# First two steps of a two-layer attention kernel in another order: clearing, second x, second layer's weights and their products

## The chip, the cores and the metric

The kernel runs on one core of one Trainium2 chip. Its time is the device time of one execution in microseconds (us). Five engines work in parallel, each on its own program: TensorE (PE) for matrix products and transposes, VectorE (DVE), ScalarE (ACT), GpSimd (POOL), and SyncE (SP), which here issues every DMA. They meet only through semaphores.

## What is computed

Two layers of attention over 16 batches. The first has a linear attention over the encoder context, a windowed attention over x itself, and a residual; the second attends from x to the context with rotary positions, and ends in a layer norm.

```
# first layer, per batch: x 256x128, context 64x128, 16 heads of 8
xn = rmsnorm(x, norm_w)
q = xn @ Wq;  k, v = split(ctx @ Wkv)
q_phi, k_phi = taylor_feature_map(q @ Wqf), taylor_feature_map(k @ Wkf)
linear_out = (q_phi @ (k_phi^T v)) / (q_phi . sum(k_phi) + 1e-6)
k_win, v_win = split(xn @ Wwin)
window_out = softmax(mask_window(q k_win^T / sqrt(8))) @ v_win
x = x + concat(linear_out, window_out) @ Wout
# second layer, 16 heads of 64
q = rope(x @ Wq1) / 8;  k = rope(ctx @ Wk1);  v = ctx @ Wv1
x = x + softmax(mask(q k^T)) @ v @ Wo1
out = layernorm(x, eps=1e-3) * gamma + beta
```

The kernel multiplies Wv1 by Wo1 head by head once, at its start, so that each batch needs one product with the context instead of two.

## The kernel before, in words

`run_steps` walks through 18 steps. In step s four stages work on four batches: L (load and norm) on batch s, A (projections, split into three bf16 parts hi, mid, lo) on batch s-1, B (first layer's attention) on batch s-2, C (second layer) on batch s-3. In step 2, the first with a stage B, the setup pieces W run too: they prepare the second layer's weights. Pieces P and K prepare keys and values of the context for two batches at a time.

`ORDERS` lists for each step the pieces in order. Every engine reads the same list and emits its own part of every piece, so an engine's program order is the list's order, with whatever the engine has no part in left out. An engine that waits in one piece holds everything of its own that stands behind. TensorE's results go through a ring of eight PSUM banks in the same order.

What the change touches, by piece:

- `L.load:0` issues x and the context of the next batch (L433, L434), `L.norm` squares them on ACT (L741), averages on VectorE (`ms`, L907) and takes the root on POOL (L1107); `L.xs` scales on ACT (L747).
- `A.xT` transposes (L526), `A.qk` projects, `A.rest`, `A.mid`, `A.lo` split that result (L924, L754, L928); `A.enc` projects the context, and for the first batch also prepares a weight: TensorE L550 to L554 needs constants that VectorE writes (`ones3`, `feat`), VectorE masks (`bd`, L938), ACT copies (`wkT`, L773). `A.emid`, `A.elo` split the encoder's part.
- `A.w0`, `A.w1`, `A.w2` copy hi, mid, lo to a scratch in DRAM (L395), and `A.rd` reads them back in stacked form (L464 to L473) into `qst`, `kst`, `qlin`, `klin`. There are two such sets of buffers. They are cleared once with constants: the first ahead of step 0, the second (`clear_q(1)`, `clear_k(1)`) inside `A.enc` of step 1.
- `W.t0`, `W.t1` transpose Wv1 (`ka`, L566), ACT copies the result to `pex` (L787), and `W.m0` to `W.m3` multiply it by Wo1 (`kb`, L574); ACT and VectorE split each product. `P.v0` to `P.v3` use the products and `vpair` holds their result. `W.k` and `W.q` split Wk1 and Wq1: VectorE casts, POOL subtracts (L1096). `P.k0`, `P.k1` use w1k.
- `B.s0` to `B.s3` are scores, whose maxima VectorE takes (`mx`, L982); `B.m` transposes the maxima and SP writes them into `qst` as two mask rows (L478); `B.t0` to `B.t3` are the transposed scores, which wait for that DMA. `:0` and `:1` are a batch's two halves of 128 rows.

All weights are loaded by `load_weights` behind step 0's list, in four groups; the semaphore of a group is waited for as a whole. Group 2 has Wv1, Wo1, Wout; group 3 has Wk1, Wq1 and the tables of the second layer. Group 3's first user is `W.k`.

Of the kernel before, what the change touches and what calls it, by code (L numbers as in the profile page):

```python
# [44 lines left out]
W = 64  # L45
# [50 lines left out]
def items(text):  # L96
# [4 lines left out]
    0: items("""  # L101
        L.load:0 L.norm:0 L.xs:0"""),
    1: items("""
        A.xT:0 A.qk:0 A.enc:0 A.vw:0 A.rest:0 A.w0:0 A.mid:0 A.lo:0 A.emid:0 A.elo:0 A.w1:0 A.w2:0 L.load:0
        L.norm:0 A.load:0 A.rd:0 L.xs:0"""),
    2: items("""
        W.t0:0 W.t1:0 A.xT:0 L.load:0 W.m0:0 A.enc:0 A.emid:0 W.k:0 A.qk:0 P.v0:1 W.m1:0 W.m2:0 W.m3:0
        P.v1:1 A.rest:0 A.elo:0 P.v2:1 B.s0:0 A.load:0 B.s1:0 A.mid:0 A.w1:0 B.s2:0 B.s3:0 B.s0:1 K.m:1
        B.m:0 A.w0:0 B.s1:1 B.lin0:0 B.s2:1 B.lin1:0 B.s3:1 A.lo:0 A.w2:0 B.lin2:0 P.v3:1 B.m:1 B.lin3:0
        P.k0:0 W.q:0 B.t0:0 B.t1:0 B.t2:0 A.rd:0 B.t3:0 P.k1:0 B.t0:1 B.t1:1 B.t2:1 P.t0:0 B.pv:0  # L110
        B.lpv:0 B.t3:1 K.vo:1 P.t1:0 B.o:0 B.pv:1 B.norm:0 B.cT:0 B.o:1 B.norm:1 B.op:0 L.norm:1 B.cT:1
        B.xT:0 L.xs:1 A.vw:0 B.op:1 B.xT:1"""),
    3: items("""
        A.xT:0 C.q0:0 B.s0:0 B.s1:0 B.s2:0 B.s3:0 A.enc:0 C.r0:0 C.q1:0 B.s0:1 A.emid:0 A.qk:0 B.m:0
        A.rest:0 A.w0:0 B.s1:1 C.q2:0 B.s2:1 B.s3:1 B.lin0:0 C.q3:0 L.load:0 C.s0:0 C.d0:0 B.lin1:0 B.lin2:0
# [137 lines left out]
def build(nc, x, ctx, mask, norm_w, wq, wkv, wqf, wkf, wwin, wout, w1q, w1k, w1v, w1o, gamma, beta,  # L253
          tab_ident, tab_window, tab_blocks, tab_rope, tab_rope_t, tab_sel, tab_big, tab_eps, out, scratch):
    es = ExitStack()
    with es:
# [131 lines left out]
        def _(sp):  # L388
            def load(group, dst, src):
                sp.dma_start(dst, src).then_inc(loaded[group], 16)  # L390
                n_loaded[group] += 16
# [7 lines left out]
            def load_weights(st):  # L399
                load(0, wq_s[:, :], wq)  # L400
                load(0, nw_s[:, :], norm_w.rearrange("(p a) -> p a", a=1))
                load(0, wwin_s[:, :], wwin)
                load(1, qfT[:, 0, :], wqf)
                load(1, kfT[:, 0, :], wkf)
                load(1, blocks[:, :], tab_blocks)
                load(1, wkv_s[:, :], wkv)
                load(1, window_f[:, :, :], tab_window)
                load(1, eps_col[:, :], tab_eps)
                load(2, ka[:, :, :], w1v.rearrange("c (a n) -> c a n", a=2))
                load(2, kb[:, :, :].rearrange("p a (k n) -> p (a k) n", n=D), w1o.rearrange("(k p) n -> p k n", p=128))  # L410
                load(2, wout_s[:, :, :], wout.rearrange("(k p) n -> p k n", p=128))
                load(2, big3[:, :], tab_big)
                load(3, qs[:, :, :], w1k.rearrange("c (a n) -> c a n", a=2))
                load(3, qT[:, 0:4, :].rearrange("c k t -> c (k t)"), w1q)
                for p in range(2):
                    load(3, cosk[S * p:S * p + S, :], tab_rope[0])
                    load(3, sink[S * p:S * p + S, :], tab_rope[1])
                load(3, cosT[:, :], tab_rope_t[0])
                load(3, sinT[:, :], tab_rope_t[1])
                load(3, sel[:, :], tab_sel)  # L420
                load(3, gamma_s[:, :], gamma.rearrange("(a n) -> a n", a=1).broadcast_to([128, D]))
                load(3, beta_s[:, :], beta.rearrange("(a n) -> a n", a=1).broadcast_to([128, D]))
# [65 lines left out]
                        dst = b.of(out)[:, 128 * j:128 * j + 128, :].rearrange("a t c -> t (a c)")  # L488
                        sp.dma_start(dst, yo[:, j, :]).then_inc(c_out[j], 16)

            run_steps(sp, emit, {0: load_weights})
            for j in range(NJ):
                sp.wait_ge(c_out[j], 16 * NB)

# [364 lines left out]
        def _(dve):  # L859
# [36 lines left out]
            def emit(step):  # L896
                for name, j in step.items:
# [31 lines left out]
                    if name == "A.enc":  # L929
                        if b.first:  # L930
                            dve.wait_ge(loaded[1], n_loaded[1])
                            dve.wait_ge(cleared, 1)
                            v.memset(ones3[0:3, :], 1.0).then_inc(consts, 1)
                            v.tensor_copy(qfT[:, 1:H0, :], qfT[:, 0:1, :].broadcast_to([FD, H0 - 1, HD0])).then_inc(consts, 1)
                            v.tensor_copy(kfT[:, 1:H0, :], kfT[:, 0:1, :].broadcast_to([FD, H0 - 1, HD0])).then_inc(consts, 1)
                            clear_q(1)
                            dve.wait_ge(prep_pe, 1)
                            v.tensor_tensor(out=bd[:, :], in0=r[:, 0:128], in1=blocks[:, :], op=ALU.mult).then_inc(prep_ev, 1)  # L938
                            clear_k(1)
                        dve.wait_ge(a_ehi, b.at(1, 1))  # L940
# [282 lines left out]
```

## Time and profile before

| | |
|---|---|
| time, median of 3 runs | 590.03 us (588.99 to 593.03) |
| the profiled execution's own time | 591.79 us |
| its span | 590.0 us |
| PE busy | 536.6 us (91%) |
| DVE busy | 466.8 us (79%) |
| ACT busy | 409.0 us (69%) |
| POOL busy | 273.6 us (46%) |
| DMA share of hardware queue 1 | 59.8% |

The span is the profiled part of one execution; its own time is 1.79 us longer. The shares are averages over all 18 steps. The change is in the first 50 us, where PE is busy 2.76 us of the ten from 20 to 30 us, so the rows that matter are those of that stretch and not the averages.

### The profile page before, as it was taken

What the parts mean: (1) busy time and instruction counts of PE and PEld (TensorE: products, weight loads), DVE (VectorE), ACT (ScalarE), POOL (GpSimd) and SP (SyncE); (2) the same over time, 40 slices, a digit from 0 to 9 for tenths busy, and PEclk for the clock granted to TensorE, in tenths of its full rate; (3) what the DMA queues carried; (4) which work ended last, traced back from release to release, by engine and by line L of the source; (5) the groups of instructions that cost most, each with busy time, mean ns of one, the idle gap of its engine ahead of it and who ended that gap; (6) DMA issues with size and microseconds to landing.
All of it is one profiled execution on the core that took longest, in us unless ns stands there. A gap on an engine that the chain in (4) does not pass through costs nothing.

```text
span 590.0 us, 16442 instructions
## 1 busy us (share of the span) xinstructions
PE 536.6 (91%) x6349; PEld 452.5 (77%) x6349; DVE 466.8 (79%) x1118; ACT 409.0 (69%) x953; POOL 273.6 (46%) x305
## 2 busy tenths in 40 slices
PE   2497999999999989999999999999999999998874
PEld 1375778788878878798878878797878878797863
DVE  6463787889788878879789888889689888977883
ACT  2356675969678775869678785969678786868531
POOL 2113345456454545456354545455454646535233
PEclk9999899999999999999999999999999999999978
DMA  6778459295936677294836768294916677491000
GB/s 197 153 116 122 64 118 138 65 124 128 109 50 117 109 134 111 63 139 109 109 55 114 113 124 121 63 148 112 121 31 118 109 132 103 90 122 42 1 6 13
DMA packets 151122, 59.21 MB, mean 100 GB/s; under 512 B 83334, under 2 KB 148614, under 8 KB 151046
## 3 DMA queue, kind: packets, MB, share of 16 engines
q1 hardware_dynamic: 151046, 58.17, 59.8%
q8 instruction: 51, 0.84, 0.7%
q14 instruction: 25, 0.20, 0.1%
HBM read 33.23 MB, written 16.25 MB: 84 GB/s over the span
## 4 chain that ended last, share of the span: by engine, by line
PE 53%; DVE 16%; ACT 9%; DMA 7%; SPq 5%; issue 5%; POOL 5%; POOLq 0%; ACTq 0%; DVEq 0%
PE ring L716 9%; PE ring L701 6%; DVE mx L982 5%; ACT qs L844 4%; DMA qst<-feat 4%; PE ring L708 4%; PE ring L646 4%; PE ring L633 3%; PE ring L637 3%; SPq L395 2%; PE ring L672 2%; PE ring L503 2%; ACT wt L812 2%; PE ring L505 2%; PE ring L504 2%
## 5 line engine op out<-in xcount | busy, mean ns | idle before, releaser
L1131 POOL TENSOR_TENSOR pex<-pex,rsum 128x512 f32<-128x512 f32 x64 | 65.7, 1044 | 104.9 <-DVE rsum L1051 104.9
L1121 POOL TENSOR_TENSOR qs<-qs,sinT 128x512 f32<-128x512 f32 x60 | 79.1, 1331 | 52.7 <-ACT qs L844 52.3
L844 ACT COPY qs<-ring 64x512 f32<-64x512 f32 x128 | 74.4, 582 | 38.8 <-PE ring L505 31.5
L982 DVE TENSOR_REDUCE mx<-ring 128x4 f32<-128x512 f32 x128 | 82.0, 677 | 0.1
L820 ACT ACTIVATE pt<-ring 128x512 f32<-128x512 f32 x128 | 69.1, 598 | 10.5 <-PE ring L637 9.6
L701 PEld LDWEIGHTS ring<-kbd,qT 128*128 128x128 f32 x512 | 68.2, 194 | 2.2
L701 PE MATMUL ring<-kbd,qT 128*128 128x128 f32 x512 | 68.3, 277 | 0.0
L716 PE MATMUL ring<-vo,pT 128*128 128x128 f32 x512 | 65.6, 283 | 1.0 <-ACT pT L853 1.0
L716 PEld LDWEIGHTS ring<-vo,pT 128*128 128x128 f32 x512 | 62.4, 199 | 1.8 <-issue 1.4
L1034 DVE TENSOR_REDUCE mx<-ring 128x8 f32<-128x512 f32 x64 | 43.8, 685 | 19.3 <-PE ring L701 18.7
L633 PE MATMUL ring<-ident_b,window 128*128 128x512 bf16 x128 | 48.8, 382 | 10.4 <-DMA qst<-feat 10.0
L613 PEld LDWEIGHTS ring<-kst,qst 112*128 112x128 bf16 x512 | 39.6, 97 | 15.7
L637 PEld LDWEIGHTS ring<-qst,kst 114*128 114x128 bf16 x512 | 39.5, 97 | 15.6
L1014 DVE TENSOR_TENSOR qT<-ring,cosT 128x512 f32<-128x512 f32 x64 | 43.1, 682 | 9.4 <-ACT qs L844 9.2
L613 PE MATMUL ring<-kst,qst 112*128 112x128 bf16 x512 | 49.6, 218 | 0.0
L637 PE MATMUL ring<-qst,kst 114*128 114x128 bf16 x512 | 49.5, 218 | 0.0
L610 PE MATMUL ring<-window,ident_b 128*128 128x512 bf16 x128 | 49.1, 383 | 0.3 <-DMA kst<-stack 0.3
L853 ACT COPY pT<-ring 128x512 f32<-128x512 f32 x64 | 36.3, 589 | 18.2 <-PE ring L708 16.4
L849 ACT ACTIVATE pex<-pex 128x512 f32<-128x512 f32 x64 | 40.6, 634 | 11.9 <-DVE pex L1041 11.7
L1041 DVE TENSOR_TENSOR pex<-ring,mx 128x512 f32<-128x512 f32 x64 | 44.0, 687 | 1.7
L1125 POOL TENSOR_TENSOR qT<-qT,qs 128x512 f32<-128x512 f32 x30 | 40.5, 1350 | 7.1 <-DVE qT L1014 3.9
L1048 DVE TENSOR_REDUCE lsum<-pex 128x8 f32<-128x512 f32 x64 | 42.3, 661 | 1.4 <-ACT pex L849 1.4
(162 smaller groups left out, 1347.9 us busy)
## 6 DMA issues: line engine op xcount, KB each, us to landing
vo<-vpair SPq DMA_DIRECT2D x32, 256.0 KB, 4.7
qst<-stack SPq DMA_DIRECT2D x32, 192.0 KB, 6.2
kst<-stack SPq DMA_DIRECT2D x16, 384.0 KB, 9.0
qlin<-stack SPq DMA_DIRECT2D x32, 192.0 KB, 6.4
kst<-stack SPq DMA_DIRECT2D x16, 288.0 KB, 6.1
stack<-hi SPq DMA_DIRECT2D x16, 240.0 KB, 2.4
stack<-hi SPq DMA_DIRECT2D x16, 192.0 KB, 2.3
stack<-mid SPq DMA_DIRECT2D x16, 160.0 KB, 3.5
```

The lines of the kernel that those rows point to most:

```text
L610: mm(r, ident_b[:, :], window[:, j, :, :].broadcast_to([128, 4, 128]), start=True, stop=False)
L613: last = mm(r[:, 128 * k:128 * k + 128], qst[p][0:KS, h, j, :, :].rearrange("r e t -> r (e t)"), kst[p][0:KS, h, 128 * j:128 * j + 128], s ...
L633: mm(r, window[:, j, 0, :], ident_b[:, :].rearrange("k (a t) -> k a t", a=1).broadcast_to([128, 4, 128]), start=True, stop=False)
L637: last = mm(r[:, 128 * k:128 * k + 128], kst[p][0:KT, h, 128 * j:128 * j + 128], qst[p][0:KT, h, j, :, :].rearrange("r e t -> r (e t)"), s ...
L701: last = mm(r[:, 128 * k:128 * k + 128], qT[:, 4 * i + k, 128 * j:128 * j + 128], kbd[p][:, 4 * i + k, :], start=False, stop=k == 3)
L716: last = mm(r[:, 0:128], pT[:, k // 4, k % 4, :], vo[p][:, k, :], start=k == 0, stop=k == PAIRS - 1)
L820: nc.scalar.activation(pt[:, j, 4 * g:4 * g + 4, :].rearrange("r h t -> r (h t)"), r, ACT.Exp, scale=float(HD0) ** -0.5).then_inc(ring_dra ...
L844: last = cp(qs[64 * e:64 * e + 64, n % 2, :], r[64 - 64 * e:128 - 64 * e, :])
L982: v.tensor_reduce(out=mx[:, j, 4 * g:4 * g + 4], in_=r.rearrange("t (h r) -> t h r", r=128), axis=AX.X, op=ALU.max).then_inc(ring_drained[ ...
L1041: v.tensor_tensor(out=pex[:, i, :].rearrange("t (h s) -> t h s", s=S), in0=ring[:, bank, :].rearrange("t (h s) -> t h s", s=S), in1=top, o ...
L1121: g.tensor_tensor(out=part, in0=part, in1=sin, op=ALU.mult).then_inc(c_qp, 1)
L1131: g.tensor_tensor(out=pex[:, i, :].rearrange("t (h s) -> t h s", s=S), in0=pex[:, i, :].rearrange("t (h s) -> t h s", s=S), in1=rs, op=ALU ...
```

## The change

Step 1's list is reordered: `A.rest` and `A.mid` come ahead of `A.enc`, the load of the next x comes ahead of the copies, `A.vw` goes nearly to the end. Step 2's list is reordered: `W.m0` to `W.m3` come around `A.xT`, in front; `A.qk` ahead of `A.enc`; `W.k` between `B.m:0` and `B.s1:1`; the `P.v` pieces later. `clear_k(1)` moves from inside `A.enc` to behind `A.elo`. Group 3 of the loads moves from `load_weights`, behind step 0, to `load_late`, behind step 1.

```diff
     1: items("""
-        A.xT:0 A.qk:0 A.enc:0 A.vw:0 A.rest:0 A.w0:0 A.mid:0 A.lo:0 A.emid:0 A.elo:0 A.w1:0 A.w2:0 L.load:0
-        L.norm:0 A.load:0 A.rd:0 L.xs:0"""),
+        A.xT:0 A.qk:0 A.rest:0 A.mid:0 A.enc:0 L.load:0 A.w0:0 A.lo:0 A.emid:0 A.elo:0 A.w1:0 A.w2:0 L.norm:0
+        A.vw:0 A.load:0 A.rd:0 L.xs:0"""),
     2: items("""
-        W.t0:0 W.t1:0 A.xT:0 L.load:0 W.m0:0 A.enc:0 A.emid:0 W.k:0 A.qk:0 P.v0:1 W.m1:0 W.m2:0 W.m3:0
-        P.v1:1 A.rest:0 A.elo:0 P.v2:1 B.s0:0 A.load:0 B.s1:0 A.mid:0 A.w1:0 B.s2:0 B.s3:0 B.s0:1 K.m:1
-        B.m:0 A.w0:0 B.s1:1 B.lin0:0 B.s2:1 B.lin1:0 B.s3:1 A.lo:0 A.w2:0 B.lin2:0 P.v3:1 B.m:1 B.lin3:0
...
+        W.t0:0 W.t1:0 W.m0:0 W.m1:0 A.xT:0 W.m2:0 W.m3:0 L.load:0 A.qk:0 A.enc:0 A.emid:0 A.rest:0 A.elo:0
+        B.s0:0 B.s1:0 A.load:0 A.mid:0 A.w0:0 A.w1:0 B.s2:0 B.s3:0 P.v0:1 B.s0:1 K.m:1 B.m:0 W.k:0 B.s1:1 B.lin0:0
+        P.v1:1 B.s2:1 B.lin1:0 B.s3:1 A.lo:0 A.w2:0 B.lin2:0 P.v2:1 P.v3:1 B.m:1 B.lin3:0 P.k0:0 W.q:0 B.t0:0 B.t1:0
...
                 load(2, big3[:, :], tab_big)
+
+            def load_late(st):
                 load(3, qs[:, :, :], w1k.rearrange("c (a n) -> c a n", a=2))
...
-            run_steps(sp, emit, {0: load_weights})
+            run_steps(sp, emit, {0: load_weights, 1: load_late})
...
                             v.tensor_tensor(out=bd[:, :], in0=r[:, 0:128], in1=blocks[:, :], op=ALU.mult).then_inc(prep_ev, 1)
-                            clear_k(1)
...
                         v.tensor_tensor(out=lo[:, EN], in0=erest[:, :], in1=mid[:, EN], op=ALU.subtract).then_inc(a_elo, 1)
+                        if b.first:
+                            clear_k(1)
```

The changed file's line numbers are one to two higher than before's from `load_late` on (and one lower inside SP's helpers); the instructions are the same.

On VectorE, in step 1, these rows stand in a row before: the clearing of the second `qst`, `bd` (written as `wt`), the rest of the clearing, then the splits and the mean of batch 1.

```order
L869 MEMSET qst 128x2048
L938 TENSOR_TENSOR wt<-ring,wt 128x128
L874 MEMSET kst 128x2048
L875 MEMSET qlin 128x1024
L876 MEMSET klin 128x512
L942 TENSOR_TENSOR erest<-ring,hi 128x64
L944 CAST ident_b<-ident 128x128
L945 CAST window<-wt 128x256
L924 TENSOR_TENSOR rest<-ring,hi 128x512
L928 TENSOR_TENSOR lo<-rest,mid 128x512
L948 TENSOR_TENSOR lo<-erest,mid 128x64
L907 TENSOR_SCALAR ms<-ssq 128x2
```

And in the changed kernel:

```order
L870 MEMSET qst 128x2048
L939 TENSOR_TENSOR wt<-ring,wt 128x128
L942 TENSOR_TENSOR erest<-ring,hi 128x64
L944 CAST ident_b<-ident 128x128
L945 CAST window<-wt 128x256
L929 TENSOR_TENSOR lo<-rest,mid 128x512
L948 TENSOR_TENSOR lo<-erest,mid 128x64
L875 MEMSET kst 128x2048
L876 MEMSET qlin 128x1024
L877 MEMSET klin 128x512
L908 TENSOR_SCALAR ms<-ssq 128x2
```

The three memsets moved from ahead of the splits to behind them; they now stand directly in front of batch 1's mean. `rest` (L925) moved further up, ahead of the constants that precede the first row.

On TensorE, at the start of step 2, before: the transposes of Wv1, those of batch 1 (`xs`, `ca`), one product W.m0, the encoder's projection, and A.qk.

```order
L566 MATMUL ring<-ident,ka 128x128 x8
L526 MATMUL ring<-ident,xs 128x128 x2
L527 MATMUL ring<-ident,ca 128x64
L574 MATMUL ring<-kb,pex 128x128 x4
L558 MATMUL ring<-ctxT,wkf_s 128x64
L559 MATMUL ring<-wkv_s,ctxT 128x128
L503 MATMUL ring<-xnU,wq_r 128x256
```

In the changed kernel:

```order
L567 MATMUL ring<-ident,ka 128x128 x8
L575 MATMUL ring<-kb,pex 128x128 x8
L527 MATMUL ring<-ident,xs 128x128 x2
L528 MATMUL ring<-ident,ca 128x64
L575 MATMUL ring<-kb,pex 128x128 x8
L504 MATMUL ring<-xnU,wq_r 128x256
```

Two products now stand ahead of batch 1's transposes and two directly behind them.

On SP, where step 1 ends and step 2 begins, the changed kernel has the eleven loads of group 3 behind the last read-back (`klin`) and ahead of the loads for batch 2:

```order
L474 DMA klin<-stack_1 48x8x64
L389 DMA qs<-in_L_xattn_Wk 128x1024
L389 DMA qT<-in_L_xattn_Wq 128x1024
L389 DMA cosk<-tab_rope 64x128
L389 DMA sink<-tab_rope 64x128
L389 DMA cosk<-tab_rope 64x128
L389 DMA sink<-tab_rope 64x128
L389 DMA cosT<-tab_rope_t 128x256
L389 DMA sinT<-tab_rope_t 128x256
L389 DMA sel<-tab_sel 128x2
L389 DMA gamma_s<-in_L_xattn_ln_gamma 128x128
L389 DMA beta_s<-in_L_xattn_ln_beta 128x128
```

Before, that place was this, with the eleven loads some twenty rows further up, ahead of the first copy of `hi`:

```order
L472 DMA qlin<-stack_0 48x8x256
L473 DMA klin<-stack_1 48x8x64
L433 DMA xa<-in_x 128x2x128
L434 DMA ca<-in_ctx 64x128
L439 DMA xr<-in_x 128x2x128
```

## Rows read from the trace of the kernel before

**Rows 1.** Table of stretches, one microsecond: busy per engine, granted clock, DMA
```profile
core 0: us, PE busy (x) PEld busy (x) DVE busy (x) ACT busy (x) POOL busy (x), PEclk, DMA share, GB/s
60.00:61.00 1.00, 1.00 (x6) 0.92 (x4) 0.60 (x2) 0.59 (x4) 0.00 (x0) 0.50 1.26 111
```

**Rows 2.** Chain of work that ended last: start us, us, what
```profile
22.04 2.57 DMA ca<-in_ctx
...
25.50 0.18 DVE ms L907
...
27.24 0.69 PE ring L526 x2
...
28.22 1.81 PE ring L574 x8
...
49.40 0.38 PE ring L633
```

**Rows 3.** Timeline, step 1: start us, us, engine, line, operation, idle before
```profile
12.63 0.59 ACT L751 CAST hi<-ring 128x512 bf16<-128x512 f32 x1 [4.18 <-PE ring L505]
...
13.76 0.29 DVE L938 TENSOR_TENSOR wt<-ring,wt 128x128 f32<-128x128 f32 x1
...
14.42 1.76 DVE L874 MEMSET kst<- 128x2048 f32 x1 [0.38 <-issue]
...
17.28 0.21 ACT L781 CAST hi<-ring 128x64 bf16<-128x64 f32 x1
17.32 0.48 DVE L876 MEMSET klin<- 128x512 uint32 x1
...
20.22 0.22 DVE L948 TENSOR_TENSOR lo<-erest,mid 128x64 bf16<-128x64 f32 x1
```

**Rows 4.** Timeline, SP's issues of DMAs, first 43 us
```profile
8.66 0.35 SPq L390 DMA_DIRECT2D qs<-in_L_xattn_Wk  x1
...
14.02 0.43 SPq L390 DMA_DIRECT2D beta_s<-in_L_xattn_ln_beta  x1
...
24.30 0.68 SPq L464 DMA_DIRECT2D qst<-stack  x1
...
32.07 0.62 SPq L473 DMA_DIRECT2D klin<-stack  x1
...
32.79 0.92 SPq L433 DMA_DIRECT2D xa<-in_x  x1
...
35.77 0.47 SPq L444 DMA_DIRECT2D mrow_u<-in_mask_BxS_bf  x1
...
42.51 1.96 SPq L478 DMA_DIRECT2D qst<-feat  x2
```

**Rows 5.** DMA issues from 26.8 to 29.6 us: count, KB, us to landing
```profile
kst<-stack SPq DMA_DIRECT2D x1, 384.0 KB, 8.3
```

**Rows 6.** Groups by line, TensorE, 27 to 34.5 us, then 35 to 38.4 us
```profile
L574 PE MATMUL ring<-kb,pex 64*128 64x128 f32 x12 | 3.2, 440 | 0.0
...
L574 PE MATMUL ring<-kb,pex 64*128 64x128 f32 x20 | 2.1, 285 | 0.0
```

**Rows 7.** Timeline, step 2
```profile
32.06 0.68 DVE L863 CAST w1k_r<-qs 128x1024 fp32r<-128x1024 f32 x1
...
32.89 2.35 POOL L1096 TENSOR_TENSOR w1k_r<-qs,w1k_r 128x1024 fp32r<-128x1024 f32 x1 [4.30 <-DVE w1k_r L863]
...
38.98 3.08 DVE L982 TENSOR_REDUCE mx<-ring 128x4 f32<-128x512 f32 x5
...
43.63 0.48 PE L503 MATMUL ring<-wvo_r,ctxU 128*128 128x512 f32 x1
...
44.96 0.47 PE L503 MATMUL ring<-w1k_r,ctxU 128*128 128x512 f32 x1
...
48.04 0.40 PE L505 MATMUL ring<-w1k_r,ctxL 128*128 128x512 f32 x1
```

**Rows 8.** Waits of TensorE over the span: total us, times, longest
```profile
PE ring L646 <- issue: 2.7, 1, 2.7
```

More of the change, by code:

```diff
@@ L103 @@
     1: items("""
-        A.xT:0 A.qk:0 A.enc:0 A.vw:0 A.rest:0 A.w0:0 A.mid:0 A.lo:0 A.emid:0 A.elo:0 A.w1:0 A.w2:0 L.load:0
-        L.norm:0 A.load:0 A.rd:0 L.xs:0"""),
+        A.xT:0 A.qk:0 A.rest:0 A.mid:0 A.enc:0 L.load:0 A.w0:0 A.lo:0 A.emid:0 A.elo:0 A.w1:0 A.w2:0 L.norm:0
+        A.vw:0 A.load:0 A.rd:0 L.xs:0"""),
     2: items("""
-        W.t0:0 W.t1:0 A.xT:0 L.load:0 W.m0:0 A.enc:0 A.emid:0 W.k:0 A.qk:0 P.v0:1 W.m1:0 W.m2:0 W.m3:0
-        P.v1:1 A.rest:0 A.elo:0 P.v2:1 B.s0:0 A.load:0 B.s1:0 A.mid:0 A.w1:0 B.s2:0 B.s3:0 B.s0:1 K.m:1
-        B.m:0 A.w0:0 B.s1:1 B.lin0:0 B.s2:1 B.lin1:0 B.s3:1 A.lo:0 A.w2:0 B.lin2:0 P.v3:1 B.m:1 B.lin3:0
-        P.k0:0 W.q:0 B.t0:0 B.t1:0 B.t2:0 A.rd:0 B.t3:0 P.k1:0 B.t0:1 B.t1:1 B.t2:1 P.t0:0 B.pv:0
-        B.lpv:0 B.t3:1 K.vo:1 P.t1:0 B.o:0 B.pv:1 B.norm:0 B.cT:0 B.o:1 B.norm:1 B.op:0 L.norm:1 B.cT:1
-        B.xT:0 L.xs:1 A.vw:0 B.op:1 B.xT:1"""),
+        W.t0:0 W.t1:0 W.m0:0 W.m1:0 A.xT:0 W.m2:0 W.m3:0 L.load:0 A.qk:0 A.enc:0 A.emid:0 A.rest:0 A.elo:0
+        B.s0:0 B.s1:0 A.load:0 A.mid:0 A.w0:0 A.w1:0 B.s2:0 B.s3:0 P.v0:1 B.s0:1 K.m:1 B.m:0 W.k:0 B.s1:1 B.lin0:0
+        P.v1:1 B.s2:1 B.lin1:0 B.s3:1 A.lo:0 A.w2:0 B.lin2:0 P.v2:1 P.v3:1 B.m:1 B.lin3:0 P.k0:0 W.q:0 B.t0:0 B.t1:0
+        B.t2:0 A.rd:0 B.t3:0 P.k1:0 B.t0:1 B.t1:1 B.t2:1 P.t0:0 B.pv:0 B.lpv:0 B.t3:1 K.vo:1 P.t1:0
+        B.o:0 B.pv:1 B.norm:0 B.cT:0 B.o:1 B.norm:1 B.op:0 L.norm:1 B.cT:1 B.xT:0 L.xs:1 A.vw:0 B.op:1 B.xT:1"""),
     3: items("""
```

## The prediction

> **What bounds the kernel now.** I first read the table of stretches, then the chain of work that ended last in order of time, then the timeline of the first 60 us engine by engine, because the change touches only the steps before the steady loop. One execution spans 590.0 us. The last three columns of the stretch table are granted clock, DMA share and GB/s; the granted clock is 0.50 from 60 to 61 us [rows 1], the lower of TensorE's two levels. That is the tail of a hole that I come back to.
>
> The chain [rows 2] shows who holds the start. TensorE stands still until the second x has come (its ctx lands 2.57 us after 22.04), then ACT squares, VectorE's mean `ms` at 25.50, and only at 27.24 the transposes of batch 1. From there the chain is TensorE up to 38.3, VectorE's maxima, the mask rows `qst<-feat` by DMA, and TensorE again from 49.40. So a microsecond that step 2 loses ahead of 49.40 is lost whole: after it the chain is TensorE down to the loop, whose order is unchanged.
>
> **Step 1 on VectorE.** Before, VectorE cleared `kst`, `qlin`, `klin` of the second buffer from 14.42 to 17.80, and the last `lo` ended at 20.44 [rows 3]. The change lets it wait for `hi` (ended 13.22) and do `rest` (0.69, the same form as one row of 0.68 below, taken as 0.7), to 14.0, and only then the constants and the clearing of `qst`. The first encoder product needs these constants and that clearing, so `bd`, which stood at 13.76, comes 2.9 later, at 16.7. From the start of `bd` to the end of the encoder's `hi` took 17.49 - 13.76 = 3.73 [rows 3]: now 20.4. Then come erest, two casts and both `lo`: in the trace of before erest to the end of `lo` takes 1.2 us without the wait for ACT; the last `lo` ends at 21.7 instead of 20.44. `clear_k(1)`, 3.38 us from start to end [rows 3] and 0.4 of start-up, follows in the same queue: 21.7 + 3.8 = 25.5. Behind it stands `ms` of batch 1: 25.5, and it stood at 25.50 [rows 2].
>
> So the second x lands some ten microseconds sooner, and nothing starts sooner: its place as the last releaser is taken by the clearing. ACT's copies of the transposed weights (pex) stand behind L.xs in ACT's order, so they do not move either, and **the weights' products do not fall into the idle stretch**: TensorE's wait from 20 to 27 stays. I count 0 for both.
>
> The Trainium skill says, on its page "TensorE: Matmul & The Clock Gate" (section "Architectural detail"), that ACT and DVE are strict FIFO; by that rule, as by the order above, an x that is early cannot pass a memset.
>
> **SP in step 1.** The copies of `hi`, `mid`, `lo` for the encoder wait for 20.4 instead of 17.5. Six issues of about 0.45 then end near 22.9 (before: 21.5), but the 0.97 for the second x and ctx is already spent. Mask and xr add 1.65, so A.rd starts at 24.55 where it was 24.30 [rows 4]: +0.25. Its last kst took 8.3 us to land from its issue at 26.84 [rows 5], so B.s0 can start at 35.4; before it started at 38.3 and was not waiting for that.
>
> **Step 2 up to the maxima.** TensorE had done the batch-1 transposes first (27.24) and W.m0 behind them. Now W.m0 and W.m1 stand first. W.m0 took 1.81 for eight matmuls [rows 2]. The same form ran at a mean of 440 ns between 27 and 34.5 us and at 285 ns after 35 [rows 6]: the engine works at its lower level of 1.2 GHz until about 34.6, after its long wait, and at 2.4 GHz after. So W.m0 and W.m1 take 27.85 + 3.6 = 31.5 and A.xT of batch 1 ends at 32.5 instead of 28.2: +4.3. W.m2 takes to 34.3. Behind it lie W.m3, A.qk and A.enc, in their turn 0.9 + 0.75 + 0.55 at the upper level and about 1.8 + 1.3 + 1.15 at the lower. ACT and VectorE then need 1.75 (hi, vbd, erest, rest, elo) until the first maximum. Bounds: upper level from 34.6, first maximum M at 38.3; lower level up to 38, M at 40.3. Before, M was 38.98 [rows 7]. I take the middle, M = 39.3. The three P.v products that had been done before M are still owed.
>
> **From M to the second half's transposed scores.** Two P.v are added on TensorE ahead of B.m:1 (P.v0 fits into its wait for the maxima). One costs three passes; from L503 at 43.63 [rows 7] to the end it is 0.7. So P.k0, which stood at M + 5.98 (44.96 - 38.98 [rows 7]), now stands at M + 7.4, and B.t0 of the second half, at 49.40 = M + 10.4 before, by TensorE's own work at M + 10.9, since from P.k0's start to P.k1's end, 44.96 to 48.44 [rows 7], is 3.5: 50.2. VectorE gets the 0.68 cast of w1k inside the maxima [rows 7], and ACT two vpair copies ahead of mT; both end at M + 8.0, under TensorE's time. Pool's 2.35 of w1k's rest [rows 7] ends at M + 6.6: hidden under P.k0's M + 7.4, with 0.8 to spare, as long as the weights are there.
>
> **SP in step 2, where the later loads cost.** Moved are eleven loads. They took SP from 8.66 to 14.45, 5.8 us [rows 4], while nobody waited for SP. Now they are issued behind the last klin of A.rd (32.69 before [rows 4], now 32.95), when the queues are full: there the five loads of 32.79 to 36.24 took 0.69 each [rows 4]. The bounds for eleven are 5.8, as before, and 9.9 at xa's rate of 0.92 less a little; at 0.69 it is 7.6. I take 7.0, nearer to the five rows that ran in the same stretch: 40.0. Queued behind these on SP: xa, ca, xr and two masks (2.6, to 42.6), four stack copies (2.0, to 44.6), and B.m:0, which was issued at 42.51 [rows 4] and now at 44.6. That took 2.0 for two and some 2.5 to land; I take 3.2: 47.8. B.t0 to B.t3 of the first half and P.k1 take 2.7 behind it (the first starts 0.8 after P.k0, of the 3.5 above): the second half starts at 50.5 instead of 49.40, +1.1. With 5.8 for the eleven it is 49.3, with 9.9 it is 53.4.
>
> **The sum**: 0 (x and products in step 1), and for step 2 the later of 50.2 (TensorE, M = 39.3; 49.2 to 51.2) and 50.5 (SP; 49.3 to 53.4), against 49.40: +1.1. I add 0.1 for A.rd of batch 1, which starts later but has several us of slack: **+1.2 us**. The profiled execution took 591.79, so this sum is 593.0 for its like; the three runs shown have a median of 590.03, 1.76 less. I forecast the median's like: 590.03 + 1.2 = **591.2**.
>
> **Rivals.** (a) *The late weights block VectorE.* The cast of w1k waits for all eleven loads and stands in front of three maxima, `lo` and mT. I have them landed by 43.5, some 1 us after VectorE gets there. That 43.5 is an estimate: the last issued near 39.5, and half of kst's 8.3 [rows 5] since the readback is nearly done by then. For the rival: qlin and klin stand behind that kst, and the loads behind them. Against: the loads are long rows, not the readback's short ones. It decides from 44.0 on, and then each us is one: with 9.9 us of issue, landing at 47, the cost is 4 us: 594.0. The Trainium skill's page "DMA: Bandwidth & Descriptors" (section on queues, rings and completion order) says that on each SDMA engine descriptors are consumed in ring order. By that rule the weights stay behind the whole readback, which is this rival.
>
> (b) *Faster: the hole closes.* TensorE stood still for 2.7 us inside B.pv of the second half with no releaser named [rows 8], and then ran at half speed, 0.50 [rows 1],. By the same table that lasts some 3.3 us (an estimate from this row and its neighbours), of which half would fall away. If what TensorE lacks there comes at a fixed time while the engine arrives 1.2 later, up to 2.7 + 1.6 = 4.3 falls away: 590.03 + 1.2 - 4.3 = 586.9. Against: the readback of batch 1 fills the DMA engines in that stretch and moves along with the work. It decides when the hole is under 1.5.
>
> (c) *The lower clock lasts through all four products and A.qk*, and SP is slow: M = 40.3, TensorE 51.2, SP 53.4 at worst; middle 52.6, +3.2: 593.2.
>
> (d) *Nothing measurable*: SP issues at 0.53, M = 38.3; 49.3 and 49.2 against 49.40: -0.1, 589.9.
>
> **How the numbers follow.** Forecast with its own range of 589.9 to 592.6 (it takes in d): 0.55. (a) 0.15, (b) 0.13, (c) 0.12, others 0.05. The range 588.0 to 594.0 holds the forecast, (c), the milder part of (a) and of (b), and leaves about 0.18 out. A difference under about 1%, 5.9 us, is what a measurement of this kernel can hardly tell from no change; no case above reaches it alone. Faster by over 1% would need (b) and gains of another kind: 0.03. Slower by over 1% would need (a) and (c) together: 0.05. Within 1%: 0.92.
>
> **What would show it.** In the profile of the changed kernel: ctx of batch 1 lands near 12, and yet `ms` stands at 25.5 behind the clearing, L526's second pair of transposes at 31.5 and not at 27; products of the weights in front at over 400 ns; A.rd at 24.5; the first maximum between 38.3 and 40.3; B.m:0's issue near 44.6, with eleven loads ahead of it from 33 on; the second half's B.t0 near 50.5. I am wrong if TensorE's wait before 27 shrinks, if the cast of w1k waits several us for DMA, or if the hole near 56 is gone.

## The result, and the profile after

The changed kernel took 592.69 us (median of 20 runs, 590.28 to 596.43), the kernel before, run beside it, 589.32 (median of 20, 587.29 to 596.44). The ratio is 1.0055, 95% interval 1.0037 to 1.0074: 3.2 us slower, 2.2 to 4.4. I had forecast 1.2 us slower, 591.2 with a range of 588.0 to 594.0. The result lies in that range and on the side that I had named, but the difference is 2 us more than the sum gave; the absolute number comes closer only because I had started from 590.03 for the kernel before, 0.7 above its median here. I had also written that under 1% could hardly be told from no change; with 20 runs each, 0.55% could.

The page's head for the changed kernel:

```profile
span 591.1 us, 16443 instructions
PE 539.5 (91%) x6349; PEld 454.6 (77%) x6349; DVE 466.7 (79%) x1118; ACT 408.4 (69%) x953; POOL 274.0 (46%) x305
PEclk9999899999999999999999999999999999999976
```

This execution took 592.86 us by itself. The averages are nearly those of before (PE busy 91%, DVE 79%), so the rest is read from the first 70 us. The start of step 1 on VectorE, timeline of the changed kernel (start us, us, engine, line, operation, idle before and what ended it), which answers to [rows 3]:

```profile
13.24 0.69 DVE L925 TENSOR_TENSOR rest<-ring,hi 128x512 f32<-128x512 f32 x1 [2.22 <-ACT hi L752]
...
16.45 0.22 DVE L939 TENSOR_TENSOR wt<-ring,wt 128x128 f32<-128x128 f32 x1
20.13 0.22 DVE L942 TENSOR_TENSOR erest<-ring,hi 128x64 f32<-128x64 f32 x1 [3.47 <-ACT hi L782]
...
21.80 1.76 DVE L875 MEMSET kst<- 128x2048 f32 x1 [0.37 <-issue]
...
25.10 0.10 DVE L908 TENSOR_SCALAR ms<-ssq 128x2 f32<-128x2 f32 x1
```

`bd` (written as `wt`) came at 16.45, the clearing behind the last `lo`, and `ms` at 25.10, where it had been 25.50 [rows 2]. VectorE stood idle for 3.47 us ahead of `erest`, about as long as the clearing that had filled that place before (3.38). So x came early and nothing gained by it.

TensorE from there, same view, which answers to [rows 2, 6]:

```profile
27.37 3.78 PE L575 MATMUL ring<-kb,pex 64*128 64x128 f32 x16 [5.41 <-ACT pex L788]
31.08 0.69 PE L527 MATMUL ring<-ident,xs 128*128 128x128 f32 x2
...
31.70 3.78 PE L575 MATMUL ring<-kb,pex 64*128 64x128 f32 x16
...
39.84 0.63 PE L614 MATMUL ring<-kst,qst 112*128 112x128 bf16 x4
40.27 0.59 PE L611 MATMUL ring<-window,ident_b 128*128 128x512 bf16 x1
40.69 0.39 PE L614 MATMUL ring<-kst,qst 112*128 112x128 bf16 x4
```

The transposes of batch 1 moved from 27.24 to 31.08, behind two products. Scores that stood 0.22 us apart in the kernel before at that place stand 0.43 apart here until 40.69.

The chain of work that ended last, in the changed kernel (start us, us, what), which answers to the second part of [rows 2]:

```profile
32.46 0.62 SPq L389
...
38.34 5.69 DMA beta_s<-in_L_xattn_ln_beta
...
44.05 0.69 DVE w1k_r L864
44.74 1.79 DVE mx L984 x3
46.54 1.30 DVE lo L929
...
47.85 0.34 SPq L394
...
48.71 0.67 SPq L479
...
49.43 1.77 DMA qst<-feat
...
51.33 0.38 PE ring L634
```

Before, this stretch ran over the maxima and SP to TensorE at 49.40 [rows 2]. Now the eleven late loads lead it: the last lands at 44.03, the cast of w1k follows at once, and then three maxima, `lo`, its write and the mask. TensorE begins the second half's transposed scores at 51.33. I use this mark, the first L633 (L634) that waits for the mask of the second half, for all runs below.

VectorE and GpSimd at that place, timeline of the changed kernel, which answers to [rows 7]:

```profile
39.51 2.47 DVE L984 TENSOR_REDUCE mx<-ring 128x4 f32<-128x512 f32 x4
42.31 0.69 DVE L984 TENSOR_REDUCE mx<-ring 128x4 f32<-128x512 f32 x1 [0.33 <-PE ring L614]
...
44.05 0.69 DVE L864 CAST w1k_r<-qs 128x1024 fp32r<-128x1024 f32 x1 [0.69 <-DMA beta_s<-in_L_xattn_ln_beta]
...
44.89 2.39 POOL L1098 TENSOR_TENSOR w1k_r<-qs,w1k_r 128x1024 fp32r<-128x1024 f32 x1 [16.78 <-DVE w1k_r L864]
...
46.46 1.37 DVE L929 TENSOR_TENSOR lo<-rest,mid 128x512 bf16<-128x512 f32 x1
```

The subtraction `lo` took 1.37 us; in the kernel before the same form took half of that (timeline of the kernel before):

```profile
44.31 0.68 DVE L928 TENSOR_TENSOR lo<-rest,mid 128x512 bf16<-128x512 f32 x1
```

Counted from the first maximum to the end of `lo`, it was 38.98 to 44.99 before, 6.01, and is 39.51 to 47.84, 8.33. The 2.3 more are, but for 0.1, the cast (0.69), its wait for the loads (0.69), `lo` (0.69 more) and a wait for TensorE's scores (0.33).

The hole of [rows 8], a stretch in which TensorE stands still with no releaser named, is still there, in the table of TensorE's waits:

```profile
PE ring L647 <- issue: 1.9, 1, 1.9
```

### The profile page after: what moved, and what is told of

The parts are those of the page before. It is cut to its first block, busy times and chain, and to the rows that moved or that the text cites. A ratio compares the mean times of both kernels' runs of the same rounds, so it can differ in the third digit from the quotient of the medians.

```text
span 591.1 us, 16443 instructions
## 1 busy us (share of the span) xinstructions
PE 539.5 (91%) x6349; PEld 454.6 (77%) x6349; DVE 466.7 (79%) x1118; ACT 408.4 (69%) x953; POOL 274.0 (46%) x305
## 4 chain that ended last, share of the span: by engine, by line
PE 60%; DVE 13%; ACT 8%; DMA 5%; SPq 5%; POOL 5%; issue 4%; POOLq 0%; ACTq 0%; DVEq 0%
PE ring L717 9%; PE ring L702 7%; PE ring L709 5%; DMA qst<-feat 4%; PE ring L647 4%; ACT qs L845 4%; PE ring L634 4%; PE ring L638 4%; DVE mx L984 3%; PE ring L504 3%; PE ring L673 3%; PE ring L506 3%; PE ring L505 3%; ACT wt L813 2%; PE ring L611 2%
## 5 line engine op out<-in xcount | busy, mean ns | idle before, releaser
L845 ACT COPY qs<-ring 64x512 f32<-64x512 f32 x128 | 74.3, 581 | 39.3 <-PE ring L506 31.8
L821 ACT ACTIVATE pt<-ring 128x512 f32<-128x512 f32 x128 | 69.1, 597 | 10.9 <-PE ring L638 9.9
L634 PE MATMUL ring<-ident_b,window 128*128 128x512 bf16 x128 | 48.8, 382 | 10.0 <-DMA qst<-feat 9.4
L614 PEld LDWEIGHTS ring<-kst,qst 112*128 112x128 bf16 x512 | 40.3, 99 | 16.3 <-issue 1.1
L638 PEld LDWEIGHTS ring<-qst,kst 114*128 114x128 bf16 x512 | 39.5, 97 | 15.6
```

The lines of the kernel that those rows point to most:

```text
L614: last = mm(r[:, 128 * k:128 * k + 128], qst[p][0:KS, h, j, :, :].rearrange("r e t -> r (e t)"), kst[p][0:KS, h, 128 * j:128 * j + 128], s ...
L634: mm(r, window[:, j, 0, :], ident_b[:, :].rearrange("k (a t) -> k a t", a=1).broadcast_to([128, 4, 128]), start=True, stop=False)
L638: last = mm(r[:, 128 * k:128 * k + 128], kst[p][0:KT, h, 128 * j:128 * j + 128], qst[p][0:KT, h, j, :, :].rearrange("r e t -> r (e t)"), s ...
L821: nc.scalar.activation(pt[:, j, 4 * g:4 * g + 4, :].rearrange("r h t -> r (h t)"), r, ACT.Exp, scale=float(HD0) ** -0.5).then_inc(ring_dra ...
L845: last = cp(qs[64 * e:64 * e + 64, n % 2, :], r[64 - 64 * e:128 - 64 * e, :])
```

## The experiments

All times are in us. "Mark" is the start of the second half's B.t0 in each run's own profiled execution, "M" the first maximum of step 2, "first xT" the start of batch 1's transposes. The last column is the ratio to the kernel before, run on the same chip, with its 95% interval.

| run | ms | first xT | M | mark | ratio |
|---|---|---|---|---|---|
| before | 25.50 | 27.24 | 38.98 | 49.40 | |
| before_again | 25.12 | 26.85 | 38.90 | 48.98 | 0.9995 (0.9974 to 1.0016) |
| after | 25.10 | 31.08 | 39.51 | 51.33 | 1.0055 (1.0037 to 1.0074) |
| after_again | 25.09 | 31.08 | 39.50 | 51.37 | 1.0043 (1.0016 to 1.0070) |
| loads_early | 25.09 | 31.08 | 39.51 | 50.25 | 1.0038 (1.0010 to 1.0067) |
| lo_first | 25.10 | 31.09 | 39.52 | 50.72 | 1.0019 (0.9999 to 1.0039) |
| clear_back | 21.55 | 27.75 | 36.30 | 52.58 | 1.0037 (1.0015 to 1.0059) |
| old_products | 25.10 | 26.77 | 38.34 | 48.58 | 0.9984 (0.9961 to 1.0007) |
| clear_back_old2 | 21.55 | 23.43 | 36.07 | 45.81 | 0.9953 (0.9922 to 0.9985) |
| x_early | 20.38 | 22.1 | 35.87 | 45.70 | 0.9964 (0.9936 to 0.9993) |
| pool_clear | 22.04 | 23.77 | 36.86 | 47.07 | 0.9946 (0.9915 to 0.9976) |
| pool_clear_late | 20.56 | 22.3 | 35.04 | 45.20 | 0.9935 (0.9900 to 0.9970) |

**Both kernels again.** The yardstick for all others: the changed kernel and the kernel before, unedited.

> The changed kernel once more, for the spread between executions. Theory 1 (the cost arises ahead of the steady loop only): the first product of the second layer (C.q0 of batch 0) starts at 66.1 to 66.2 us again, as in the profile after, against 64.80 before, and the ratio to before is near 1.003 (+1.4 us). Rival (the two profiled executions do not show it all; a second place costs 1 to 2 us more): ratio 1.005 or over, and this profile differs from the first one at a place behind 66 us.

> The kernel before once more, for the spread. Its first profiled execution took 591.79, 2.5 us above the median of 589.3 over twenty runs. Theory 1: C.q0 starts at 64.8 again and the ratio is 1.000 within 0.003. Rival (TensorE's hole of 2.7 us near 56 us with the low clock behind it is in some executions only, and in fewer of before's than of the changed kernel's): the hole is under 1.5 us here, C.q0 starts near 63, and the time is near 589.

The changed kernel is slower again, by 2.5 us (0.9 to 4.1). The marks repeat within 0.04 us in the changed kernel and within 0.4 in the kernel before; their distance is 51.35 less 49.19 (means of two), 2.16 us. What lies behind the mark repeats less well. The first product of the second layer (C.q0), which I had expected at 66.1 and 64.8 again, came at 64.90 and 63.79, 1.25 and 1.01 us sooner than in the first profile of its kernel; and the first output's last step on GpSimd came 44.6 and 45.9 us behind the mark in the two profiles of the changed kernel, 45.9 and 46.5 in the two of the kernel before.

**loads_early: the eleven loads back behind step 0.**

```
-            run_steps(sp, emit, {0: load_weights, 1: load_late})
+            run_steps(sp, emit, {0: load_all})
```

> The changed kernel with the second layer's weights (group 3) asked for where they were before, behind step 0; all else stays changed. Theory 1 (the eleven late loads are the larger part): VectorE's cast of w1k starts at about 43.3 without a wait for DMA (44.05 in the profile after), B.m:0 is issued by SP at 43.4 (44.28), C.q0 starts about 1.0 earlier, at 65.2, and the time falls by 1.0 us against the changed kernel. Rival (the order of the products is the larger part): C.q0 stays within 0.3 of 66.15.

The mark fell from 51.35 to 50.25. The cast began at 42.96 without a wait and the first mask was issued at 43.06 (44.28 in the changed kernel). The chain ahead of the mask no longer has one of the loads in it (same columns as above):

```profile
46.28 0.24 PE ring L510
...
46.55 0.59 ACT vpair L811
47.13 0.15 ACT feat L821
...
47.31 0.06 DVE feat L992
```

So the loads cost 1.1 us at the mark, and what is left, TensorE's `P.v` products, ACT's copy of them and the mask's `feat` behind it, costs as much again over the kernel before. The ratio, 1.0038, can't be told from the changed kernel's 1.0043: the 1.1 us are seen at the mark and not in the medians.

**clear_back: the clearing back to its old place in A.enc**, all else as in the changed kernel.

```
                             v.tensor_tensor(out=bd[:, :], ...)
+                            clear_k(1)
...
                         v.tensor_tensor(out=lo[:, EN], ...)
-                        if b.first:
-                            clear_k(1)
```

> The changed kernel with one edit undone: the clearing of the second kst, qlin and klin stands inside A.enc again, where VectorE waits 3.47 us for ACT in the changed kernel. Theory 1: the mean of batch 1 (ms) moves from 25.1 to 21.5, TensorE's first product of the weights from 27.4 to 23.9, its wait from 5.4 to 2.0; but the cast of w1k still waits for the last of the eleven late loads (landed 44.0), so the second half's B.t0 stays between 50.5 and 51.4 and the time falls by under 1 us. Rival (the late start of batch 1 is what costs; the late loads do not): the second half's B.t0 comes at 48 or earlier and the time falls by 3 us against the changed kernel.

VectorE now clears while it would wait for ACT, and `ms` follows `lo` at once (timeline of clear_back, VectorE):

```profile
17.05 1.76 DVE L875 MEMSET kst<- 128x2048 f32 x1 [0.38 <-issue]
...
21.37 0.20 DVE L949 TENSOR_TENSOR lo<-erest,mid 128x64 bf16<-128x64 f32 x1
21.55 0.17 DVE L908 TENSOR_SCALAR ms<-ssq 128x2 f32<-128x2 f32 x1
```

`ms` came 3.55 us sooner and M 3.2 sooner, and yet the mark came later than in the changed kernel, at 52.58, behind the 50.5 to 51.4 that I had expected. The cast waited 2.19 us for the loads, to 44.26, and now TensorE was what waited (timeline of clear_back, TensorE):

```profile
47.71 0.77 PE L504 MATMUL ring<-w1k_r,ctxU 128*128 128x512 f32 x1 [0.31 <-POOL w1k_r L1097]
48.27 0.63 PE L505 MATMUL ring<-w1k_r,ctxU 128*128 128x512 f32 x1
```

Its table of stretches, with the granted clock third from the end:

```profile
50.00:51.00 1.00, 1.00 (x8) 0.73 (x7) 1.00 (x4) 0.60 (x1) 0.13 (x1) 0.50 0.05 8
51.00:52.00 1.00, 1.00 (x12) 0.74 (x11) 0.39 (x1) 0.90 (x2) 1.00 (x1) 1.00 0.16 26
```

The late loads set a fixed time: in all four profiles that have them the last one landed between 43.9 and 44.3. Whoever comes earlier waits longer, and TensorE, which had stood still several times between 44.5 and 47.7, was granted 0.50 until 51. So the late loads hide what the clearing costs: its place mended alone gave nothing at the mark, nor in the median. The run with both mended and step 2's new order kept was not made.

**old_products: loads early, and step 2 in the order of before but for `A.qk`**, which stays ahead of `A.enc`.

```
-        W.t0:0 W.t1:0 W.m0:0 W.m1:0 A.xT:0 W.m2:0 W.m3:0 L.load:0 A.qk:0 A.enc:0 A.emid:0 A.rest:0 A.elo:0
...
+        W.t0:0 W.t1:0 A.xT:0 L.load:0 W.m0:0 A.qk:0 A.enc:0 A.emid:0 W.k:0 P.v0:1 W.m1:0 W.m2:0 W.m3:0
...
```

> The changed kernel with the loads early and step 2's old list, except that A.qk stays ahead of A.enc. Theory 1: what is left of the cost with the loads early (the second half's B.t0 at 50.25 there, 49.2 before) is the order of step 2; here it comes at 48.7 to 49.2, M (first maximum) at 38.6 to 39.0, and the ratio to before is 1.000 within 0.002. Rival (step 1's new list costs it): it stays at 50.

The mark is at 48.58, 1.67 below loads_early and 0.6 below the kernel before, at a ratio of 0.9984, which can't be told from 1. So step 1 as the change has it (with `A.qk` ahead) costs nothing, and the order of step 2 costs 1.67 at the mark. 1.17 of them lie ahead of M (39.51 against 38.34). In the ratios the order of step 2 is 3.2 us, from 1.0038 to 0.9984, with some 2 us of doubt either way (an estimate from the two intervals).

**clear_back_old2: all three undone** (late loads, order of step 2, place of the clearing), so that of the change only step 1's list is left and `A.qk`'s place in step 2. It ran twice.

> As old_products, and the clearing back inside A.enc: of the change only step 1's new list remains, with the second x asked for ahead of the copies. Theory 1: the second x becomes a gain only now, since nothing stands between it and its mean: ms at 21.5, batch 1's transposes at 23.7 (27.2 before), first maximum near 35.5, bounded by the kst read-back landing near 35; the second half's B.t0 near 46, time 3.2 us below before, ratio 0.9945. Rival (the read-back through DRAM holds the start, so the x is no gain): first maximum at 38 or later, ratio 1.000.

> clear_back_old2 once more in five rounds, for an interval: the profile of its first run has B.t0:1 at 45.81, 3.4 us under the 49.2 of the kernel before, and its ratio was 0.9953 (0.9922 to 0.9985), which is 2.8 us. If time at B.t0:1 comes through to the end: ratio 0.993 to 0.996. If the loop gives it back: 0.997 to 1.000.

Marks at 45.81 and 45.94, 3.3 us below the kernel before; ratios 0.9953 and 0.9965 (0.9939 to 0.9991), 2.8 and 2.1 us faster. This is the gain that an early x can give: `ms` from 25.1 to 21.5, and 2.8 us at the mark against old_products, which differs in the clearing's place alone. In the first of the two the chain then goes over the read-back (same columns):

```profile
26.53 8.77 DMA kst<-stack
...
35.43 0.38 PE ring L616
```

**x_early: the same, with x asked for ahead of the eleven loads, the splits behind `A.enc`, `A.vw` last.**

```
     1: items("""
+        A.xT:0 A.qk:0 L.load:0 A.enc:0 A.rest:0 A.w0:0 A.mid:0 A.emid:0 A.lo:0 A.elo:0 L.norm:0 A.w1:0 A.w2:0
+        A.load:0 A.rd:0 L.xs:0 A.vw:0"""),
...
+                        if step.number == 1:
+                            load_late(st)
```

> The part of the changed kernel that the diff announces but does not get: x of the second layer asked for ahead of the eleven loads, clearing of the second set in VectorE as in the kernel before, mask splits behind A.enc, A.vw at the end of the first step, and the second step in the order of before with A.qk ahead of A.enc. Theory: the first step ends when x, the stack's read-back and the clearing allow; in clear_back_old2 the mean square came at 21.5 and the read-back was held by SP's queue. Expected the mean square at 20.7 to 21.6, the first transposes of xT at 22.4 to 23.7, the first maximum at 34.9 to 36.1, B.t0:1 at 44.7 to 45.9 and a ratio of 0.991 to 0.996. Rival: the loads land later for having been asked for behind x, and w1k's cast waits as in the changed kernel: B.t0:1 at 46.5 or later and a ratio of 0.996 or more.

`ms` came at 20.38, 1.2 ahead of clear_back_old2, M 0.2 and the mark 0.1 ahead of its first run, and the ratio is the same within its interval. TensorE was busy without a pause from 23.98, when the first product began, to 34.9, and `rest` at 34.48 and the first scores at 35.22 stand behind the products W.m1 to W.m3 (24 in 3.52) and two `P.v`: TensorE's work, a good part of it at the slow rate, had taken the place of x. The mark was inside what I expected, the ratio at the edge between theory and rival (0.996).

**pool_clear: GpSimd clears the second set instead of VectorE**, over x_early's lists.

```
-                            clear_q(1)
...
-                            clear_k(1)
...
+                for part, value in ((qst[1]..., 0.0), (kst[1]..., twice), (qlin[1]..., 0.0), (klin[1]..., 0.0)):
+                    pool.wait_ge(stacks_cleared, n)
+                    g.memset(part, value).then_inc(stacks_cleared, 1)
```

> A version meant to beat both: GpSimd, idle from 8.6 to 25 us, clears the whole second set of buffers; the second x is asked for ahead of group 3, which goes early; A.enc ahead of A.rest as before; step 2's old list with A.qk first. Theory 1: ms at 20.5, batch 1's transposes at 22.2, A.rd issued from 22 (24.3 before), kst landing at 32.8, first maximum at 34, second half's B.t0 near 44.5: 4.7 us below before, ratio 0.992. Rival (GpSimd's memsets slow VectorE down while both write): VectorE's rows in that stretch are up to twice as long and the gain is under 2 us.

The ratio is 0.9946, which can't be told from x_early's 0.9964, and the mark is 1.4 later than in x_early (47.07 against 45.70; I had expected 44.5 and a ratio of 0.992). The rival that I had named came true in one row, but the gain is over its 2 us (timeline of pool_clear, GpSimd and VectorE):

```profile
8.50 3.52 POOL L1159 MEMSET qst<- 128x4096 bf16 x1
...
9.95 0.21 DVE L871 CAST ctxU<-ring 128x64 fp32r<-128x64 f32 x1
10.08 2.08 DVE L871 CAST xnU<-xnT 128x256 fp32r<-128x256 f32 x1
12.07 1.83 POOL L1159 MEMSET kst<- 128x2048 f32 x1
12.08 0.20 DVE L923 TENSOR_TENSOR ctxL<-ring,ctxU 128x64 fp32r<-128x64 f32 x1
12.21 0.41 DVE L925 TENSOR_TENSOR xnL<-xnT,xnU 128x256 fp32r<-128x256 f32 x1
```

The cast of xnU, 0.28 us in the changed kernel, took 2.08, and ended 0.14 us behind GpSimd's memset (8.50 + 3.52 = 12.02). The subtraction `xnL` took 0.41 beside the next memset, as in the changed kernel: not every instruction is drawn out.

**pool_clear_late: GpSimd waits with its memsets until VectorE has split xn.**

```
                 pool.wait_ge(stacks_cleared, 4)
+                pool.wait_ge(a_xnT, 1)
```

> pool_clear with GpSimd's first memset of the second set held back until VectorE has split xn (A.xT). Theory: in pool_clear VectorE's cast of xnU took 2.08 us (10.08 to 12.16) instead of 0.28 because GpSimd's memset of qst ran from 8.50 to 12.02 beside it. Held back: the cast takes 0.28 to 0.35 us again, the products of A.qk begin at 10.9 to 11.1 instead of 12.77. What VectorE does after, beside the memsets, is drawn out in its place, so that only part of the 1.8 us comes through: the second layer's mean square at 20.6 to 21.6 (22.04 in pool_clear) and B.t0:1 at 45.7 to 46.7 (47.07). Rival, the cast waited for its input or the memset's length alone matters and not when it runs: the cast is again about 2 us or the marks stay within 0.3 us of pool_clear's.

The cast took 0.28 again, `A.qk` began at 10.97 instead of 12.77, `ms` came at 20.56 instead of 22.04 and the mark at 45.20, 0.5 earlier than I had expected. Two small casts that now lie beside a memset were drawn out in turn, from 0.22 and 0.29 to 0.61, and ended at 18.26 and 18.40, just behind the memset (16.38 + 1.80 = 18.18):

```profile
17.65 0.61 DVE L950 CAST ident_b<-ident 128x128 bf16<-128x128 f32 x1
17.79 0.61 DVE L951 CAST window<-wt 128x256 bf16<-128x256 f32 x1
```

With 586.84 us (median of 12, 581.33 to 588.99) against 589.76 it beats the kernel before by 3.8 us (1.8 to 5.9), and its interval lies wholly below the changed kernel's. It has the earliest mark and the lowest ratio of all, but the ratio can't be told from those of pool_clear, x_early and clear_back_old2.

**lo_first: the changed kernel with `lo` ahead of w1k's cast.**

```
-        ... K.m:1 B.m:0 W.k:0 B.s1:1 B.lin0:0 P.v1:1 B.s2:1 B.lin1:0 B.s3:1 A.lo:0 A.w2:0
+        ... K.m:1 B.m:0 A.lo:0 W.k:0 B.s1:1 B.lin0:0 P.v1:1 B.s2:1 B.lin1:0 B.s3:1 A.w2:0
```

> The changed kernel with VectorE's split of the second mask's remainder (A.lo) put ahead of the cast of w1k in step 2. Theory: in the changed kernel that subtraction took 1.37 us and not 0.68 because GpSimd's subtraction of w1k (2.39 us, 44.89 to 47.28) runs beside it. Put ahead, it ends before GpSimd begins: expected 0.68 to 0.75 us for it, the write and read-back of the second head's mask asked for about 1 us sooner (before.m:1's issue at 47.5 to 47.9 instead of 48.8), the second half of the second B.t at 50.1 to 50.6 instead of 51.35, and the median 0.5 to 1 us under the changed kernel's. Rival 1, the subtraction is slow for another reason (its operands, or the DMA writes next to it): it takes 1.3 us wherever it stands and nothing moves. Rival 2, something that VectorE now does beside GpSimd (a maximum or the cast of w1q) takes the slowness over: its own row grows by 0.5 us or more and B.t0:1 stays within 0.3 us of 51.35.

VectorE in its timeline, which stands against the row of 1.37 above:

```profile
42.94 0.67 DVE L929 TENSOR_TENSOR lo<-rest,mid 128x512 bf16<-128x512 f32 x1
43.93 0.69 DVE L864 CAST w1k_r<-qs 128x1024 fp32r<-128x1024 f32 x1 [0.32 <-DMA beta_s<-in_L_xattn_ln_beta]
```

The same subtraction took 0.67 as soon as GpSimd's did not run beside it. No other row of VectorE took the slowness over, and the second mask was issued at 47.63 instead of 48.71. The mark is at 50.72, 0.63 earlier and a little later than the 50.1 to 50.6 that I had expected, because the chain now ran over GpSimd's subtraction, which itself waits for the late loads, and from there over TensorE (same columns as above):

```profile
44.77 2.39 POOL w1k_r L1098
...
47.41 0.47 PE ring L504
```

Its ratio is 1.0019 (0.9999 to 1.0039) against the changed kernel's 1.0055 and 1.0043: 1.4 to 2.1 us less, more than the 0.63 at the mark, and the intervals just overlap.

Step 1's new list with step 2's old one as it stood (step1_only) is the run that would price step 1 by itself. I had expected 1.000 within 0.002 for it. It has no time: in that combination ACT writes the encoder's part of `hi` for the next batch without waiting until SP's copy of the last one has read it, which is a race. So `A.qk` stayed ahead of `A.enc` in each run with an old step 2, and no run prices step 1's list without it.

## Why the prediction was right or wrong

**Step 1, right, and shown.** I had `bd` at 16.7 (16.45), the last `lo` at 21.7 (it ended at 21.43), `ms` at 25.5 behind the clearing (25.10), A.rd at 24.55 (24.21), and counted the early x at 0: it brought `ms` forward by nothing. In old_products, which has step 1's list and `A.qk`'s new place, M is 0.6 sooner than in the kernel before and the mark too; no run separates the two. clear_back says that the clearing was what ate the gain: 3.55 us of `ms`. What I did not say is that the clearing was free where it had stood: VectorE would have waited there for ACT's `hi` anyway, 3.47 us in the profile of after.

**Step 2 up to the maxima, right in its time, and in part by luck.** Transposes forecast at 31.5 came at 31.08, M forecast at 39.3 came at 39.51. But the slow stretch lasted longer than either of my bounds: to 40.7, against 34.6 and 38. With it slow to 38 my own sum gives M = 40.3; M came 0.8 sooner, since TensorE began the products at 27.37 and not at 27.85 and was through with all four and the transposes at 35.41, where that sum has 36.1. And the term itself, the cost of the order ahead of M, was too small: I had 0.3 (39.3 against 38.98), the runs have 1.17 (loads_early against old_products, 39.51 and 38.34). The 0.6 that old_products gained on the kernel before, and that I had at 0, hid it.

I also called the stretch TensorE's lower level of 1.2 GHz. The distances between 128x512 matmuls suggest it, 0.43 against 0.22 us; the column of the granted clock does not. It reads 1.00 in each microsecond from 24 to 53 us in both kernels, in the same executions in which it reads 0.58 and 0.50 near 61 (table of stretches, changed kernel, granted clock third from the end):

```profile
38.00:39.00 1.00, 1.00 (x7) 0.59 (x6) 0.36 (x2) 0.69 (x4) 0.00 (x0) 1.00 1.00 397
```

I had read the level off the durations alone. What it is stays open.

**From M to the mark, right in its size.** I had M + 10.9 and 50.2 with the loads left out; loads_early, which has them early, has M + 10.7 and 50.25. It gets there over ACT and VectorE (`feat` ends 47.58, M + 8.07, where I had M + 8.0) and the mask behind them, and not over TensorE's own products, which I had named as the bound. I could have seen that they were close: M + 8.0 and the 2.66 us from the mask's issue to the mark in the kernel before (46.74 to 49.40) give M + 10.7.

**SP and the late loads: here the size failed.** I had the later loads at 50.5, 0.3 above the order alone, by way of SP: eleven issues in 7.0 us, B.m:0 at 44.6. SP was quicker, 32.46 to 38.77, 6.3 us, and B.m:0 was issued at 44.28 (44.85 in after_again). It did not matter, since the loads cost 1.1 at the mark by the way of rival (a), to which I had given 0.15. Two terms were missing. First the weights: "landed by 43.5, some 1 us after VectorE gets there", of which I charged nothing; they landed at 44.03 and, in after_again, 44.24, and the cast waited 0.69 and 1.26. My own threshold for (a) was 44.0. Second GpSimd's subtraction: I wrote "hidden under P.k0's M + 7.4, with 0.8 to spare", looked only at who waits for its result, and not at what it does to VectorE beside it. It doubled `lo`, 0.69 us, and P.k0 waited for it besides. lo_first shows the second term by itself, 0.63 at the mark. The path in the changed kernel is the second mask and not the first: its issue was late by 1.97 us (48.71 against 46.74).

**What the marks leave over.** The account at the mark is 1.1 for the loads, 1.67 for step 2's order and -0.6 for step 1 with `A.qk`'s place: 2.16 us, where I had 1.1. The medians have 3.2 (2.2 to 4.4) and 2.5 (0.9 to 4.1). They put it on the order of step 2 (3.2 between loads_early and old_products) and nearly nothing on the loads (0.3 between after_again and loads_early), each with some 2 us of doubt, so that the split is shown at the mark only. Between the mark and the first output profiles of one kernel differ by 1.3 us, so I can't say whether the remaining 0.3 to 1 us is a cost of its own or chance. It stays open.

**The rivals.** (a) is what happened, at a price of 0.8 over what I had for the loads (0.3) and not of 3. For its worst case I had quoted the rule of ring order; by that rule the loads wait for the read-back ahead of them, whose last kst was issued at 26.85 and took 8.0. The last load, 64 KB, took 5.69 from its issue at 38.34, while that kst was down by 35. In the kernel before the same load, behind the same ten and with no read-back ahead, took 3.7 from its issue at 14.02. So 2.0 us more go with the new place, and not enough for the landing at 47 that the rival needed. (b) fell: the hole was 1.9 and 1.6 us in the two profiles of the changed kernel, 2.7 and 2.0 in the two of the kernel before. Between the means some 0.6 us closed, of the 4.3 that I had allowed, and the two profiles of one kernel differ by nearly as much. (c) came true in its cause, the slow stretch through all four products, and not in its price, since M was 39.5 and SP was not slow. (d) fell.

## What to carry to other kernels

Before work is moved away from a place, see whether the engine would have been waiting there: the clearing cost nothing in ACT's shadow and 3.5 us of `ms` behind it. A load that is asked for later sets a fixed time for its first user; price that user's wait and all that stands behind it in its queue, not only the issues. And if one engine's work moves "under" another's, look at what runs on VectorE and GpSimd at the same time, since their durations are not independent.

## What the runs showed of the hardware

**VectorE and GpSimd can block each other.** A cast of 128x256 took 2.08 us instead of 0.28 beside GpSimd's memset and ended 0.14 us behind it; `lo` took 1.37 instead of 0.68 beside GpSimd's subtraction, which ended at 47.28, and `lo` ended 0.56 later, a little under its own length. In loads_early GpSimd's subtraction ended at 46.16 and `lo`, 45.55 to 46.71, ended 0.55 behind. The maxima, which read PSUM, ran beside the same subtraction at 0.6 us each. The Trainium skill's page "SBUF — State Buffer", section "Who interferes with whom", describes this: the two share a pair of ports as an exclusive lock; a VectorE instruction with two SBUF inputs contends with a GpSimd instruction that reads SBUF and not with one that only writes it; a cast can enter a two-port mode, and then whoever issues first has the pair for the whole instruction. The trace agrees: `lo` has two SBUF inputs and GpSimd's subtraction reads SBUF; the long rows beside memsets are casts; and in pool_clear `xnL`, with two SBUF inputs, took its usual 0.41 beside the memset of kst. Had I applied it to W.k's new place, the 0.69 us of `lo` would have been in the sum.

**On GpSimd the type of a memset counts.** kst's as f32 took 1.83 us on GpSimd and 1.76 on VectorE. qst's, written as bf16, took 3.52 for the same bytes that VectorE clears as 32-bit words in 1.76, klin's 0.95 against 0.48. GpSimd had nothing else to do from 8.5 to 22 us; against x_early, where VectorE clears, the mark came 0.5 us sooner in pool_clear_late and 1.4 later in pool_clear.

**The slow stretch.** In the changed kernel scores stood 0.43 us apart until 40.69 at a granted clock of 1.00; in clear_back the same spacing from 48 to 51 us came with a granted clock of 0.50. So the same slowness shows in that column in one place and not in the other, and it lasted 13 us behind TensorE's wait (27.37 to 40.7) in the one and 3 in the other. Why, no run here tells.
